# One-hot operands from 16-bit values with four items innermost, and a new split of the item rows among three engines

### Which function is being tuned?

```python
# x: 625 x 768, src and dst: 20000 edges (dst sorted), node numbers below 625
def gatv2(x, src, dst, Ws, bs, Wd, bd, attn):
    H, D = attn.shape
    fs = (x @ Ws + bs).reshape(-1, H, D)
    fd = (x @ Wd + bd).reshape(-1, H, D)
    e = leaky_relu(fs[src] + fd[dst], 0.2)
    logits = einsum('ehd,hd->eh', e, attn)
    ex = exp(logits - segment_max(logits, dst)[dst])
    alpha = ex / segment_sum(ex, dst)[dst]
    return elu(segment_sum(alpha[:, :, None] * fs[src], dst))

h = layer_norm(gatv2(n, src, dst, W1s, b1s, W1d, b1d, attn1) + n, ...)   # n = layernorm(x), 8 heads
x = x + layer_norm(gatv2(h, src, dst, Wos, bos, Wod, bod, attno), ...)   # 1 head
x = x + moe(layernorm(x))       # 16 experts, one shared, 768 -> 1536 -> gelu, norm -> 768
```

### Which lines change?

All operands of the one-hot comparisons become 16-bit: the lanes (`lane16`), the local node numbers (`local16`), the columns of the items (`col16`, copied by ScalarE beside the 32-bit `col`) and the iotas, which GpSimd now writes with each number four times in a row. The one-hots are laid out with the four items innermost, so that TensorE reads each of them in steps of four elements. Of the four `to_item` rows of a pass VectorE now makes rows 2 and 3, GpSimd row 0 and ScalarE row 1; TensorE takes them in the order 2, 3, 1, 0. The wide iota and `col16` lie in the space of `lin_row`, which is 128 partitions high for it.

```diff
-    hot = flat[...].bitcast(F16).rearrange("e (b s u n) -> e b s u n", b=2, s=2, u=G)
+    hot = flat[...].bitcast(F16).rearrange("e (b s w n u) -> e b s w n u", b=2, s=2, w=G // FOUR, u=FOUR)
...
-            lane_one = sb("lane_one", [P, 2, FOUR, EB], F16, order)
-            to_lane = sb("to_lane", [P, BUFS, FOUR, 2, EB], F16, order)
+            lane_one = sb("lane_one", [P, 2, EB, FOUR], F16, order)
+            to_lane = sb("to_lane", [P, BUFS, 2, EB, FOUR], F16, order)
+            iota_lane = sb("iota_lane", [P, EB, FOUR], F16, order)
+            lane16 = sb("lane16", [P, COLS], F16, order)
+            local16 = sb("local16", [P, 2, COLS], F16, order)
...
 order_pool
+                pool.wait_ge(total_ok, 1)
+                nc.gpsimd.iota(iota_n, pattern=[[1, P], [0, FOUR]], base=1, channel_multiplier=0,
+                               allow_small_or_imprecise_dtypes=True).then_inc(iota_ok, 1)
...
-                    for u in range(2):
-                        c = i * FOUR + u
-                        nc.gpsimd.tensor_scalar(to_item[:, i % BUFS, u, :], slot_item[0:P, 0:NQI], item_f[:, c:c + 1], None,
-                                                ALU.is_equal).then_inc(item_hot, 1)
+                    nc.gpsimd.tensor_scalar(to_item[:, i % BUFS, 0, :], slot_item[0:P, 0:NQI],
+                                            item_f[:, i * FOUR:i * FOUR + 1], None, ALU.is_equal).then_inc(item_hot, 1)
 order_pe
-                            last = nc.tensor.matmul(bank[e][:, 0:NQI], to_lane[:, i % BUFS, u, e, :],
+                            last = nc.tensor.matmul(bank[e][:, 0:NQI], to_lane[:, i % BUFS, e, :, u],
 order_act
-                    for u in range(2):
-                        c = i * FOUR + 2 + u
+                    c = i * FOUR + 1
...
+                for e in range(2):
+                    nc.scalar.copy(col16[:, e, :], bank[e][:, 0:NQI]).then_inc(col_ok, 1)
 order_dve, lanes(i)
-                    link(nc.vector.tensor_tensor(lane_one[:, i % 2], iota16[0:P, 0:EB].unsqueeze(1).to_broadcast([P, FOUR, EB]),
-                                                 lane_f[:, at].unsqueeze(2).to_broadcast([P, FOUR, EB]), ALU.is_equal))
+                    link(nc.vector.tensor_tensor(lane_one[:, i % 2], iota_lane[:],
+                                                 lane16[:, at].unsqueeze(1).to_broadcast([P, EB, FOUR]), ALU.is_equal))
                     nc.vector.tensor_tensor(
-                        to_lane[:, i % BUFS], lane_one[:, i % 2].unsqueeze(2).to_broadcast([P, FOUR, 2, EB]),
-                        local1[:, :, at].rearrange("p s c -> p c s").unsqueeze(3).to_broadcast([P, FOUR, 2, EB]),
-                        ALU.mult).then_inc(lane_hot, 1)
+                        to_lane[:, i % BUFS], lane_one[:, i % 2].unsqueeze(1).to_broadcast([P, 2, EB, FOUR]),
+                        local16[:, :, at].unsqueeze(2).to_broadcast([P, 2, EB, FOUR]), ALU.mult)
+                    for u in (2, 3):
+                        c = i * FOUR + u
+                        last = nc.vector.tensor_scalar(to_item[:, i % BUFS, u, :], slot_item[0:P, 0:NQI],
+                                                       item_f[:, c:c + 1], None, ALU.is_equal)
+                    last.then_inc(lane_hot, 1)
 hots
-                    last = nc.vector.tensor_tensor(hot[:, o % 2, e],
-                                                   col[:, e, o * G:(o + 1) * G].unsqueeze(2).to_broadcast([EB, G, P]),
-                                                   iota_n.unsqueeze(1).to_broadcast([EB, G, P]), ALU.is_equal)
+                    four = [EB, G // FOUR, P, FOUR]
+                    last = nc.vector.tensor_tensor(hot[:, o % 2, e], iota_n.unsqueeze(1).to_broadcast(four),
+                                                   col16[:, e, o * G:(o + 1) * G].rearrange("e (w u) -> e w u", u=FOUR)
+                                                   .unsqueeze(2).to_broadcast(four), ALU.is_equal)
 count
-                    last = nc.tensor.matmul(psum[0:P, bass.ds(at, P)], hot[:, o % 2, 1, u, :], hot[:, o % 2, 0, u, :],
+                    last = nc.tensor.matmul(psum[0:P, bass.ds(at, P)], hot[:, o % 2, 1, u // FOUR, :, u % FOUR],
+                                            hot[:, o % 2, 0, u // FOUR, :, u % FOUR],
```

More of the change, by code:

```diff
@@ L167, in graph_layers @@
     flat = counts[:].rearrange("p t n -> p (t n)")
-    hot = flat[:, 0:4 * G * P // 2].bitcast(F16).rearrange("e (b s u n) -> e b s u n", b=2, s=2, u=G)
+    hot = flat[:, 0:4 * G * P // 2].bitcast(F16).rearrange("e (b s w n u) -> e b s w n u", b=2, s=2, w=G // FOUR, u=FOUR)
     col = flat[:, 2000:2000 + 2 * NQ].rearrange("e (s q) -> e s q", s=2)
-    iota_n = flat[:, 2512:2512 + P]
     zeros = flat[:, 2640:2640 + 256].bitcast(F16)
@@ L199, in graph_layers @@
             minus_item = sb("minus_item", [P, COLS], F32, order)
-            lane_f = sb("lane_f", [P, COLS], F32, order)
             iota16 = sb("iota16", [128, NQ], F16, order)
@@ L235, in graph_layers @@
         kept, layer = ExitStack(), ExitStack()
-        lin_row = sb(f"lin_row{k}", [P, H, N], F32, kept)
+        lin_row = sb(f"lin_row{k}", [128, H, N], F32, kept)
+        if k == 0:
+            spare16 = lin_row[:, 0:2, :].rearrange("p h n -> p (h n)").bitcast(F16)
+            iota_n = spare16[:, 0:P * FOUR].rearrange("p (n u) -> p n u", u=FOUR)
+            col16 = spare16[:, P * FOUR:P * FOUR + 2 * NQI].rearrange("p (s q) -> p s q", s=2)
         parts = [[sb(f"{side}_{half}{k}", [P, T, D], F32R, layer) for half in ("hi", "lo")] for side in ("fs", "fd")]
@@ L249, in graph_layers @@
             if k == 0:
+                iota_ok = sem("iota_ok")
                 (edges_in, x_in, group_ok, const_ok, absent_ok, tab_set, total_ok, ranked, place_ok, item_hot,
@@ L309, in order_pool @@
                                     allow_small_or_imprecise_dtypes=True))
-                link(nc.gpsimd.iota(iota_n, pattern=[[1, P]], base=1, channel_multiplier=0,
+                link(nc.gpsimd.iota(iota_lane[:], pattern=[[1, EB], [0, FOUR]], base=0, channel_multiplier=0,
                                     allow_small_or_imprecise_dtypes=True))
@@ L342, in order_pe @@
                     pe.wait_ge(lane_hot, i + 1)
[L343 to L347, removed]
+                    for u in (2, 3, 1, 0):
+                        if u == 0:
+                            pe.wait_ge(item_hot, i + 1)
+                        elif u == 1:
+                            pe.wait_ge(item_hot_act, i + 1)
                         for e in range(2):
-                            last = nc.tensor.matmul(bank[e][:, 0:NQI], to_lane[:, i % BUFS, u, e, :],
-                                                    to_item[:, i % BUFS, u, :], start=(i == 0 and u == 0),
-                                                    stop=(i == COLS // FOUR - 1 and u == FOUR - 1))
+                            last = nc.tensor.matmul(bank[e][:, 0:NQI], to_lane[:, i % BUFS, e, :, u],
+                                                    to_item[:, i % BUFS, u, :], start=(i == 0 and u == 2),
+                                                    stop=(i == COLS // FOUR - 1 and u == 0))
                     last.then_inc(permuted, 1)
@@ L366, in order_act @@
                         act.wait_ge(permuted, i - BUFS + 1)
-                    for u in range(2):
-                        c = i * FOUR + 2 + u
[L369 to L372, removed]
+                    c = i * FOUR + 1
+                    link(nc.scalar.activation(away_item[:, i % 2, :], slot_item[0:P, 0:NQI], ACT.Abs,
+                                              bias=minus_item[:, c:c + 1]))
+                    nc.scalar.activation(to_item[:, i % BUFS, 1, :], away_item[:, i % 2, :], ACT.Relu,
+                                         scale=-1.0, bias=1.0).then_inc(item_hot_act, 1)
                     if i == NORM_AT:
@@ L391, in order_dve @@
                                                     op0=ALU.mult, op1=ALU.add))
+                link(nc.vector.tensor_copy(local16[:], local1[:]))
                 link(nc.vector.scalar_tensor_tensor(out=group[:], in0=tile_of[:, 1, :], scalar=float(T),
@@ L444, in order_dve @@
                 link(nc.vector.tensor_scalar(minus_item[:], item_f[:], -1.0, None, ALU.mult))
-                nc.vector.scalar_tensor_tensor(out=lane_f[:], in0=item_f[:], scalar=-float(EB), in1=place[:],
+                nc.vector.scalar_tensor_tensor(out=lane16[:], in0=item_f[:], scalar=-float(EB), in1=place[:],
                                                op0=ALU.mult, op1=ALU.add).then_inc(place_ok, 1)
@@ L449, in order_dve @@
                 nc.vector.tensor_copy(slot_item[:], bank[5][:, 0:NQ]).then_inc(slotted, 1)
+                dve.wait_ge(slotted, 2)
                 def lanes(i):
@@ L667, in _ @@
                         order_dve(dve)
+                        dve.wait_ge(col_ok, 4)
+                        dve.wait_ge(iota_ok, 1)
                         hots(dve, 0)
@@ L1043, in sums @@
```

(2 more changed lines are left out.)

### What did one profiled run look like?

The page is one execution under the profiler, slowest core; times in us unless marked ns, Lnnn a source line. Parts: engine busy times, 40 slices in busy tenths (PEclk is TensorE's granted clock), DMA queues, the critical chain, the costliest instruction groups (busy, mean ns, idle before and its releaser), DMA issues. The chain is left out here.

```text
span 2138.8 us, 35523 instructions
## 1 busy us (share of the span) xinstructions
PE 1798.7 (84%) x8050; PEld 1311.5 (61%) x8051; DVE 1352.2 (63%) x1791; ACT 833.0 (39%) x1837; POOL 857.2 (40%) x887
## 2 busy tenths in 40 slices
PE   0458979999947588999994579999999999999998
PEld 0335557777737555777773366776777666667665
DVE  7986768888869633555553676465635666556652
ACT  0551046777645302333331132244423344344431
POOL 3791015666612100565662136333343333334332
PEclk9999989999968699999997769999999999999999
DMA  9400012111153120211112070366732688747853
GB/s 301 127 1 4 1 48 72 42 42 42 42 141 95 46 80 25 47 40 40 39 40 70 0 260 10 98 219 201 241 112 74 222 296 294 240 148 239 294 196 101
DMA packets 104999, 247.49 MB, mean 116 GB/s; under 512 B 37471, under 2 KB 38229, under 8 KB 104196
## 3 DMA queue, kind: packets, MB, share of 16 engines
q1 hardware_dynamic: 64850, 200.10, 28.4%
q10 hardware_dynamic: 18720, 28.09, 4.9%
q0 software_dynamic: 21376, 18.62, 4.5%
HBM read 219.62 MB, written 30.43 MB: 117 GB/s over the span
## 5 line engine op out<-in xcount | busy, mean ns | idle before, releaser
L1524 PE MATMUL psum<-w,work 128*128 128x384 f32 x1344 | 447.7, 491 | 13.2 <-ACT work L1627 13.2
L769 POOL DMA_INDIRECT logit_tab<-logit,idx x352 | 339.3, 964 | 245.0 <-issue 116.3
L1524 PEld LDWEIGHTS psum<-w,work 128*128 128x128 f32 x1344 | 255.0, 192 | 185.0 <-issue 21.0
L803 PE MATMUL psum<-fs_hi,pick 125*128 x704 | 250.3, 356 | 56.7 <-ACT pick L848 28.4
L1198 DVE TENSOR_TENSOR w_lo<-w_in_rows,w_hi 128x1536 fp32r<-128x1536 f32 x96 | 194.6, 2055 | 105.2 <-ACT w_hi L1195 102.9
L803 PE MATMUL psum<-fd_hi,pick 125*128 x704 | 255.7, 363 | 0.0
L899 DVE SCALAR_TENSOR_TENSOR relu<-psum,attn_s 128x768 f32<-128x768 f32 x176 | 161.6, 955 | 139.7 <-PE psum L803 122.5
L1383 POOL PARTITION_BROADCAST all_rows<-row x112 | 201.7, 1801 | 96.5 <-DMA row<-in_L_ffn_ln_b 57.0
L803 PE MATMUL psum<-fd_lo,pick 125*128 x704 | 239.5, 340 | 0.0
L803 PE MATMUL psum<-fs_lo,pick 125*128 x704 | 239.4, 340 | 0.0
L1195 ACT CAST w_hi<-w_in_rows 128x1536 fp32r<-128x1536 f32 x96 | 138.7, 1481 | 172.6 <-DMA w_in_rows<-in_L_ffn_fc_w 154.5
(11 more groups left out here) (318 smaller groups left out, 2764.8 us busy)
## 6 DMA issues: line engine op xcount, KB each, us to landing
w_in_rows<-in_L_ffn_fc_w SPq DMA_DIRECT2D x96, 768.0 KB, 6.0
w<-in_L_ffn_fc_w SPq DMA_DIRECT2D x96, 768.0 KB, 5.1
rows<-row_tab ACTq DMA_DIRECT2D x92, 256.0 KB
logit_tab<-absent SPq DMA_DIRECT2D x5, 2187.5 KB
pair<-logit_tab SPq DMA_DIRECT2D x5, 2187.5 KB
logit_tab<-logit,idx POOLq DMA_INDIRECT x352
weights<-in_L_gnn_W1s SPq DMA_DIRECT2D x1, 2304.0 KB
weights<-in_L_gnn_W1d SPq DMA_DIRECT2D x1, 2304.0 KB
```

The source lines that it names most:

```text
L769: nc.gpsimd.indirect_dma_start(logit_tab[k], bass.IndirectOffsetOnAxis(ap=idx[:, u:u + 1], axis=0), logit[:, u, :], None).then_inc(scatter ...
L803: last = nc.tensor.matmul(psum[0:EB, to + lo:to + hi], pick[:, i, v, side * EB:(side + 1) * EB], parts[side][half][:, bass.ds(tiles[2 * (i ...
L1524: last = nc.tensor.matmul(bank[3 + b][:, 0:HALF], hT[:, c, :], w2[:, c, b * HALF:(b + 1) * HALF], start=(c == 0), stop=(c == KF - 1))
```

### What were the times without the change?

| | |
|---|---|
| median of three executions | 2136.61 us (2132.20 to 2139.09) |
| profiled execution, its own time | 2140.43 us, span 2138.8 us |
| TensorE busy | 1798.7 us (84%) |
| VectorE busy | 1352.2 us (63%) |
| GpSimd busy | 857.2 us (40%) |
| ScalarE busy | 833.0 us (39%) |
| mean granted TensorE clock | 0.946 |

### Faster or slower?

The edit saved 1.3% of the run time.

The changed kernel takes 2110.36 us (median of four executions, 2105.75 to 2114.11) against 2136.58 us before (2132.20 to 2139.09). The ratio is 0.9874, 95% interval 0.9847 to 0.9901: 26.2 us less.

A forecast was written before the change was run, and what follows sets the result against it. The prediction took VectorE to bound the whole permutation loop after the change and TensorE the projection; 16 us from the loop plus 3 us from the projection, about 19 of 2136.6 us, gave 2118 us, range 2103 to 2132.

The forecast's parts named there:

- VectorE's cost per pass: Permutation loop: VectorE's two operations fall to about 0.38 and 0.69 us, a pass from 1.98 to about 1.5 to 1.6 us.
- The gain of the loop: Permutation loop: 0.4 us saved in each of 40 passes, a gain of 16 us that reaches the end.
- GpSimd's 1.27 us: Permutation loop: each GpSimd operation costs 1.27 us, two per pass 2.54 us before, one per pass after.
- The split: Permutation loop: GpSimd makes one operation per pass, not two; VectorE adds two comparisons of 0.2 to 0.25 us each.
- The projection stage: Projection: 46 one-hots fall from 1.19 to about 0.65 us, mostly buying nothing; 3 us for fewer late one-hots and shorter start.
- The sum: Whole kernel: loop and projection gains together about 19 us of 2136.6.
- The feared side: Double rate not taken, or TensorE pays for steps of four; old rates give about 2150 us; slower by over 0.3%: 0.08.

### Why was the prediction right in direction and range, and one step too small?

**What made the kernel 26 us faster.** The kernel's permutation loop (forty passes of four columns of edges) fell from 116.0 to 86.8 us, and the end of the counts and the start of the edges stage moved ahead by 27 us with it. The cause is that VectorE's two operations per pass run at nearly double rate: the comparison that makes `lane_one` fell from 688 to 423 ns and the product `to_lane` from 1294 to 721 ns. They are shorter themselves, and GpSimd's comparisons wait less for them. With the new operands and layout but the old split of the item rows the loop took 83.65 us and the kernel 2104.48 us, ratio 0.9856; with the new split but the old operands and layout the loop took 119.7 us and the kernel 2140.07 us, ratio 1.0014. The 16-bit type alone brings nothing: with 16-bit operands in the old layout the kernel took 2142.47 us, ratio 1.0027, and `to_lane` 1248 ns. Whether the new layout would do it with 32-bit second operands was not run.

**VectorE's cost per pass (right).** The prediction halved the cost per element and had 0.38 and 0.69 us for the two operations, 1.5 to 1.6 us for a pass; measured were 0.42, 0.72 and, in a steady pass, 1.51 us. The added comparisons took 0.32 us each where 0.20 to 0.25 were taken, but a pair of them only 0.53 us, since they overlap. That VectorE bounds the steady pass afterwards also held. The Trainium skill states, in "VectorE: DVE Perf Modes", section "What auto-detection actually checks", that the engine takes two elements per cycle if every tensor is 16-bit with a step of one. By that rule a repeated innermost operand stays at the old rate; the trace agrees, with 681 and 1248 ns for it against 423 and 721 ns.

**The gain of the loop (the step that failed: its size).** The prediction took 0.4 us a pass times 40, 16 us; the loop gave 29.2. In the first 27 passes the step held: VectorE bounded them before, and they fell from 77.8 to 66.3 us, 11.5 us or 0.43 us each. In the last 13, from 129.22 us to the copy of the result, it failed: they fell from 38.2 to 20.5 us, 17.7 us where 13 times 0.4 is 5.2. The prediction took every pass of before at VectorE's 1.98 us, although its own rows had GpSimd at 2.54 us per pass and busy 40.0 of 40 us from 120 to 160 us. There a pass took 2.56 us, so the saving was 1.05 us each and not 0.4; and after VectorE's last operation the loop went on for 5.5 us (161.8 to 167.4), while GpSimd finished its comparisons, against 0.9 us in the changed kernel.

**GpSimd's 1.27 us (not seen as a wait).** The prediction kept 1.27 us per comparison as GpSimd's own cost. It is 0.76 us plus waiting for VectorE. When only VectorE's second operands were moved to PSUM, with all the rest of the kernel as before, GpSimd's comparison fell from 1268 to 781 ns, the loop from 116.0 to 101.3 us, and the kernel to 2126.09 us, ratio 0.9954. So half of the loop's gain is to be had with VectorE's second operands still 32-bit and in the old layout, and the new operands help twice: VectorE works less, and GpSimd waits less for it. The Trainium skill states in "SBUF — State Buffer", section "Who interferes with whom", that a VectorE instruction with two inputs in SBUF contends with a GpSimd instruction that reads SBUF; the trace agrees with these numbers.

**The split (priced in the wrong column).** The prediction treated GpSimd's second comparison as something that had to go. With the doubled rate in place, GpSimd makes both in 1.57 us a pass, and handing two rows to VectorE, which is the bound for most of the loop, makes the loop 3.1 us longer (86.8 against 83.65 us). In the whole time that is within the spread.

**The projection stage (wrong, small).** 3 us were counted for cheaper one-hots and a shorter start; the stage became 2.0 us longer. Of these about 1.7 us is the granted clock, 0.97 in place of 0.98, with projection matmuls of 505 ns against 498; no run shows that the change set it. Two runs with the old one-hots of the counts at the same 0.97 (one with the new split alone, one with VectorE's second operands in PSUM) had a stage of 110.06 and 110.18 us, against 110.50 us with the new, so the count matmuls that read in steps of four cost 0.3 to 0.4 us. With only the one-hots of the counts put back as before, the kernel took 2103.61 us, which cannot be told from the changed kernel. That TensorE bounds the stage was predicted and held, and VectorE's 24 us bought less even than the 3 counted. The start did not become shorter either: the first `lane_one` came 1.0 us later.

**The sum.** Predicted were 16 + 3 = 19 us; the parts gave 29.2 in the loop, -2.0 in the stage, -1.0 ahead of the loop and +1.2 between, 27.3 us by the profile, and 26.2 by the medians. 2118 us was 8 us too high and the range held the time.

**The feared side.** One fear was that the double rate would not be taken, at about 2150 us. The run with 16-bit operands in the old layout is that case: 2142.47 us. The other was that TensorE pays for operands read in steps of four. It did in the counts, where eight matmuls took 1.08 us in place of 0.62, but most of that fell into its own idle time.

### What carries over to other kernels?

When two engines feed a loop, take the old pass from the timeline of each stretch, and not from the busy time of the engine that the change speeds up: the saving is the old pass less the new one. When an engine's operation takes longer while another engine is busy than it does alone, here 1.27 against 0.76 us, part of its cost belongs to the other engine, and the cure may lie there. For VectorE's double rate on two-input operations lay 16-bit data out so that a repeated operand varies innermost; the 16-bit type alone changed nothing. Before a few microseconds in a stage of TensorE are put down to a change, compare the granted clock of the stage in each run.

### What did the runs show of the hardware?

- A GpSimd comparison of 192 16-bit elements took from 754 to 1902 ns in the kernel before; with one of VectorE's inputs in PSUM the median was 761 ns.
- VectorE's operations are stretched too: `to_lane` took 1294 ns beside GpSimd's steady comparisons, 1248 with half of them, and 1221 with one input in PSUM, where the place of the operand differs too.
- In the loop of the changed kernel weight loads of 128 columns read in steps of four 16-bit elements were no slower than in one piece before, where both ran at the slower of two paces: eight took 1.10 us against 1.09 us, with the eight matmuls at 1.47 and 1.46 us. At the faster pace, later in the changed loop, eight such loads took 0.64 us and the matmuls 0.85 us; no run has them in one piece at that pace. In the counts, with 125 columns and both operands read in steps of four, the mean load rose from 139 to 206 ns and the eight matmuls from 0.62 to 1.08 us. Whether the number of columns or the other operand makes the difference was not tried.
- The projection stage follows the granted clock whatever the one-hots: with TensorE busy for 97 to 106 us of 108 to 111, its projection matmuls averaged 490 ns at 1.00 (2.4 GHz throughout), and 498 at 0.98, 505 to 506 at 0.97 and 509 at 0.95, where parts of the stage ran at 1.2 GHz.
